# Constant bf16 products, read by nothing, between the TensorE work of token units 4 to 9

**Profile.** How to read it: one execution, slowest core, us unless ns; L and a number is a source line. 1 busy time by engine, 2 the same in 40 slices (tenths; PEclk the granted TensorE clock), 3 DMA queues, 4 the chain that set the end, 5 groups by cost and what they waited for, 6 DMA issues and landing times. The chain is left out here.

```text
span 5481.4 us, 130035 instructions
## 1 busy us (share of the span) xinstructions
PE 5209.1 (95%) x44960; PEld 2242.6 (41%) x44960; DVE 5004.0 (91%) x9738; ACT 4032.7 (74%) x4877; POOL 201.2 (4%) x152
## 2 busy tenths in 40 slices
PE   8787999999999999999999999999999999999667
PEld 5453444444443444444434444444433333332344
DVE  4698999999999999999999999999999999992388
ACT  3223787777787787777777777777877777778469
POOL 2111000000000000000000000000000000000132
PEclk8898999999999999999999999999999999999888
DMA  5576103003003003002021030030030000000431
GB/s 153 157 188 129 22 7 47 7 5 48 5 7 47 7 5 48 5 15 39 7 34 20 5 48 6 7 47 5 7 46 7 5 7 5 7 5 6 145 105 51
DMA packets 196971, 207.69 MB, mean 38 GB/s; under 512 B 59375, under 2 KB 174706, under 8 KB 196270
## 3 DMA queue, kind: packets, MB, share of 16 engines
q1 hardware_dynamic: 192754, 189.67, 16.5%
q10 hardware_dynamic: 3584, 9.64, 0.6%
HBM read 119.39 MB, written 79.23 MB: 36 GB/s over the span
## 5 line engine op out<-in xcount | busy, mean ns | idle before, releaser
L949 DVE TENSOR_REDUCE tile_max<-s_ps 128x1 f32<-128x512 f32 (+1 forms) x8092 | 4343.5, 613 | 88.9 <-PE s_ps L820 82.0
L925 ACT ACTIVATE P<-st_ps 128x896 f32<-128x896 f32 x4200 | 3623.7, 914 | 960.9 <-PE st_ps L830 958.2
L830 PE MATMUL st_ps<-A,B 64*128 64x448 bf16 x16800 | 2115.0, 350 | 6.8 <-issue 0.5
L839 PE MATMUL o_ps<-P,V 128*17 128x448 f32 x16800 | 1988.7, 545 | 4.5 <-ACT P L925 4.5
L820 PE MATMUL s_ps<-B,A 63*128 63x512 bf16 (+1 forms) x8092 | 1729.2, 357 | 59.3 <-DVE tile_max L949 31.9
L820 PEld LDWEIGHTS s_ps<-B,A 63*128 63x128 bf16 x8092 | 575.3, 93 | 1755.8 <-DVE tile_max L949 1532.8
L830 PEld LDWEIGHTS st_ps<-A,B 64*128 64x128 bf16 x16800 | 1110.4, 94 | 369.4 <-ACT P L925 154.1
L839 PEld LDWEIGHTS o_ps<-P,V 128*17 128x17 f32 x16800 | 278.0, 95 | 666.8 <-issue 650.7
L1283 POOL TENSOR_TENSOR h<-h,att 112x768 f32 (+1 forms) x28 | 50.6, 1809 | 4716.5 <-DVE att L1196 4684.5
L513 DVE TENSOR_REDUCE tile_max<-s_ps 128x1 f32<-128x448 f32 x308 | 174.7, 616 | 48.1 <-PE s_ps L381 47.5
L1192 DVE RECIPROCAL rec<-c_ps 112x48 f32<-112x48 f32 x28 | 12.6, 452 | 192.4 <-PE c_ps L1135 190.9
(11 more groups left out here) (122 smaller groups left out, 1542.1 us busy)
## 6 DMA issues: line engine op xcount, KB each, us to landing
qk_scratch<-parts SPq DMA_DIRECT2D x84, 336.0 KB, 2.3
B<-qk_scratch SPq DMA_DIRECT2D x288, 98.0 KB, 7.2
A<-qk_scratch SPq DMA_DIRECT2D x288, 98.0 KB, 6.5
ctx_scratch<-ctx_sb SPq DMA_DIRECT2D x84, 224.0 KB, 1.9
cx<-ctx_scratch SPq DMA_DIRECT2D x28, 672.0 KB, 5.3
v_scratch<-v_sb SPq DMA_DIRECT2D x28, 357.0 KB, 3.9
V<-v_scratch SPq DMA_DIRECT2D x12, 816.0 KB, 12.6
pe_sb<-in_pe SPq DMA_DIRECT2D x28, 336.0 KB, 4.7
```

What stands on the lines that cost most here:

```text
L830: return nc.tensor.matmul(st_ps[:, r, e, 0:TILE], B[g][at, r, s, k * CHUNK:(k + 1) * CHUNK], A[g][at, r, s, it * TILE:(it + 1) * TILE], st ...
L839: mm = nc.tensor.matmul(o_ps[32 * h:32 * h + VW, 0:TILE], V[g][:, k, h, :], P[:, (g + step) % PB, h // 2, h % 2, :], start=(k == 0), stop= ...
L925: nc.scalar.activation(P[:, (g + step) % PB, r, :, :], st_ps[:, r, :, 0:TILE], ACT.Exp).then_inc(p_done, 1)
L949: nc.vector.reduce_max(tile_max[p][:, e, r, k - PORTIONS[p][0], m:m + 1], s_ps[:, bk, 0:width], axis=AX.X).then_inc(s_read, 1)
```

**Timings so far.**

- Time, median of 3 runs: 5466.57 us (5466.54 to 5471.5)
- The profiled execution: its time, and its span: 5483.94 us, 5481.4 us
- Mean granted TensorE clock over the span: 0.974 of full
- PE, DVE, ACT busy over the span: 95%, 91%, 74%
- Token stage, last maximum: about 490 us after the start

**Task.**

```python
patches = x.reshape(B, C, h, P, w, P).transpose(0, 2, 4, 1, 3, 5).reshape(B, h * w, C * P * P)
h = jnp.einsum('bnk,dk->bnd', patches, Wm) + b + pe
n = _layernorm(h)
q, k, v = (split_heads(n @ W.T + b) for W, b in ((Wq, bq), (Wk, bk), (Wv, bv)))
scores = q @ k^T / sqrt(16) + chebyshev_bias(alphas)     # 12 heads, 3136 x 3136, each image
h = h + softmax(scores) @ v
h = h + ffn(layernorm(h))                                # quantised to 4 bits
```

**Modification.** A tile `ones` of constant bf16 ones is set once. A product of `ones` (128 x 128) with `ones` (128 x 448) goes into bank 1 of `s_ps`, which nothing reads before a later product overwrites it. It is issued in each of 19 slots of units 4 to 9, 114 in all, and before each odd one of the 25 small products of unit 4, 12 in all.

```diff
+        ones = sb("ones", [128, TILE], BF16)
...
+            def idle_product():
+
+                nc.tensor.matmul(s_ps[:, 1, 0:TILE], ones[:, 0:128], ones[:], start=True, stop=True)
+
...
                     for k in range(CHUNKS):
                         n = min(CHUNK, TOKENS - k * CHUNK)
+                        if k % 2:
+                            idle_product()
                         mm = nc.tensor.matmul(s_ps[0:n, 0, k * HEADS:(k + 1) * HEADS], br_sb[0:DEG, k * CHUNK:k * CHUNK + n],
...
                 def slot(j):
+                    if BIAS_UNITS <= u < FROM and j < SLOTS - 1:
+                        idle_product()
                     for t in slot_tiles(u, j):
...
-            pe_.wait_ge(ones_set, 4)
+            pe_.wait_ge(ones_set, 5)
...
             nc.vector.memset(v_sb[:], 1.0).then_inc(ones_set, 1)
+            nc.vector.memset(ones[:], 1.0).then_inc(ones_set, 1)
```

**After the run.** The kernel needs nearly the same time, 0.27% more.

With the change the kernel takes 5483.6 us (median of 10 runs, 5476.36 to 5488.35); in the same comparison the kernel before takes 5467.99 us (10 runs, 5464.68 to 5481.21). The ratio is 1.0027, with a 95% interval of 1.0018 to 1.0035: 15.6 us slower, 0.27% by that ratio. The span of the profiled execution is 5485.8 us, at a mean clock of 0.973.

The account below looks back on a forecast made before the run. TensorE, busy with fp32 products at a varying clock, was taken to bound units 4 to 9. Added products' cost and clock gain nearly cancel, unit 10 starts 1 to 3 us earlier: 5465 us, range 5456 to 5477.

Parts of the forecast that it names:

- One more product costs about 0.19 us at full clock and 0.37 at half; the small products carry 2.2 us more: Units 4 to 9: cost of added bf16 products, read from unit 10; a full unit grows 3.6 us, six units 21.
- If the clock holds in unit 4, the small products shrink by 3 us and the rest of the unit by 7: Unit 4: products among the small ones may keep the clock up, so it ends at about 100.7 instead of 105.3.
- Bf16 products in the slots bring the clock back sooner: After waits: clock back 5.5 us later in unit 10 with bf16 products, against 14 to 20 us in fp32 alone.
- Units 5 and 6 end inside the wait for the transfer, and the last wait moves along: Units 5 and 6 end at 128, inside the wait ending at 130.96; the 9.96 us wait follows unit 9's stores.
- The baseline: Units 4 to 9 as profiled before: 9.8 us a unit at 2.4 GHz, about 16 at 1.2, waits 5.76, 1.21, 9.96.
- The way to the other side: Units 4 to 9: clock ignores the products, unit 10 some 20 us late, 5487 us; slower by over 0.2%: 0.12.

**Why the prediction was wrong.**

The change made the kernel 15.6 us slower (5483.6 us against 5467.99). The forecast was 5465, with 5477 at the top of its range. **The main cause is the 12 bf16 products that went between the small products of unit 4**, whose stretch grew from 8.0 to 16.7 us with them. Two steps of the forecast failed there: the price of such a product, and the clock that was to hold. Kept alone, without any in the slots, they made the kernel 10.1 us slower (5480.77 against 5470.62, ratio 1.0015, 1.0006 to 1.0024). The 114 in the slots alone added 5.2 us (5475.81 against 5470.62), which is not clear of zero (0.9996 to 1.0014). The tile of ones without any product added nothing (5467.76 against 5470.62). Against that kernel, which was timed together with these two, the 12 products cost 13.0 us and the 114 in the slots 8.1; there the slots' cost is clear of the spread.

| kernel | time, us | against before, us | units 4 to 9, us | of these the small products, us | mean clock, units 4 to 9 |
|---|---|---|---|---|---|
| before, the profiled execution | | | 104.90 | 7.9 | 0.72 |
| tile only | 5467.76 | -2.9 | 96.64 | 8.0 | 0.79 |
| products in the slots only | 5475.81 | +5.2 | 104.29 | 8.5 | 0.88 |
| products among the small ones only | 5480.77 | +10.1 | 110.20 | 16.7 | 0.73 |
| the change | 5483.6 | +15.6 | 110.70 | 16.1 | 0.86 |

The last three columns are of one profiled execution each. Against the tile alone, units 4 to 9 grew by 7.7 us with the slots, 13.6 with the 12 products and 14.1 with the change, and the medians by 8.1, 13.0 and 15.8 (the last from another comparison), so the cost is in units 4 to 9. The two parts cost less together than their sum of 21 us: with the slots filled as well, the clock came back sooner. From the start of unit 10 to the end the executions took 5290.9 to 5299.5 us, in code that no edit touches. The two with products of 128 rows and 448 columns among the small ones were the longest (5298.4 and 5299.5), but those with 64 columns or with 6 rows took longer still (5300.8 and 5302.4) at medians near that of before, so this part says nothing of the change.

Point by point:

- **One more product costs about 0.19 us at full clock and 0.37 at half; the small products carry 2.2 us more.** This is the term that was mis-sized. The price was right in the slots, where the neighbours have 65 to 128 rows: each product took 0.19 us at full clock and 0.37 at half. A unit at full clock went from 9.84 to 12.82 us, 3.0 where 3.6 was forecast; most of the rest went under a wait of 0.36 us for VectorE that the forecast had left out. The price was wrong among the small products, which have 6 rows. There each added product cost 0.77 us at 1.2 GHz, 0.37 for its columns and 0.40 for the change from 6 rows to 128 and back. With the same 12 products at 6 rows the small products took 11.8 us instead of 16.7, and the time was level with the kernel before (ratio 1.0, 0.9986 to 1.0013). With 128 rows and 64 columns they also took 11.8. Weights for another number of rows were loaded only after the product was over, and not under it as between products of 6 rows. The Trainium skill, page "TensorEngine Tiling (Array Packing)", section "Key Properties", says that changing the tiling mode, and not just the tile, drains TensorE. The measured 0.40 us a group at 1.2 GHz fits that if products of 6 and of 128 rows run in different modes, which no run here shows. The price was read from unit 10, where no such neighbours stand.
- **If the clock holds in unit 4, the small products shrink by 3 us and the rest of the unit by 7.** It didn't hold. PEclk was 0.55 from 80 to 82 us with the products, and 0.52 with the tile alone. The clock fell 2.3 us into the small products with the change and 2.9 with the tile alone, and came back at 100.7 and 100.6. Unit 4 took 32.5 us instead of the 20.4 that the forecast gave it; 12 us of the miss are here. An estimate of the two shares: at full clock a group of one added and two small products took 0.83 us, so 12 of them and one small product would have taken about 10 us, where the forecast had 7.2 (7.97 - 3 + 2.2). The price is then about 3 of the 12 us, and the clock the other 9.
- **Bf16 products in the slots bring the clock back sooner.** Right. After the same fall the clock was back before 92 us with only the slots filled, and only after 100 with fp32 products alone, though TensorE was busy without a gap in both. At the first two waits for transfers each fall lasted 6.8 and 3.4 us with filled slots, and 6.8 to 17.1 us with empty ones. In units 5 to 9 of the changed kernel it was low only from 138.2 to 141.6, behind the wait of 2.39 us, and in the last wait, where TensorE stood idle. Those units took 78.2 us, 4 less than forecast. This gain didn't pay for the slots: with only the slots filled, units 4 to 9 took 104.29 us against 96.64 with the tile alone, 7.7 more for 114 products, and the medians differ by 8.1.
- **Units 5 and 6 end inside the wait for the transfer, and the last wait moves along.** Right in kind. The first wait shrank from 5.76 to 2.39 us and the second vanished; the last stayed at 9.65. (The forecast's own steps put the start of unit 10 1.5 to 4 us earlier, and not 1 to 3; the miss doesn't hang on that.)
- **The baseline.** The sum set the change against one profiled execution, whose units 4 to 9 took 104.90 us at a clock of 0.72. The kernel with the tile alone, the same work, took 96.64 at 0.79. The page before held the warning: the profiled execution took 5483.94 us and the median was 5466.57. Low clock that a run doesn't have can't be given back to it, so the gain was set too high even where the mechanism was right. The low stretch in unit 9, which makes most of the 8 us, is in three of the five traces with empty slots, so how often a run has it is open.
- **The way to the other side** was given as a clock that takes no notice, with 5487 us. The time was close to that, mostly by luck: among the small products the clock did take no notice, but in the slots it did, and the small products grew by 8 us where their columns at half clock come to 4.4 (12 times 0.37).

Not settled: the slots' cost, 5.2 us against the kernel before and 8.1 against the tile alone; why products of few and of many rows hold each other up; and why the clock stayed at 0.50 from 100 to 280 us when all 126 products used one row instead of 128 (5591.25 us). Those products bring fewer rows to the array and also 0.38 us of hold-up each, and the two were not tried apart.

**What to carry to other kernels.**

Before a product is put between others, compare the rows that they use, not only its columns: between 6-row products one of 128 rows cost 0.77 us at 1.2 GHz, twice the time of its columns, and the same one with 6 rows cost only that time. Filler that is meant to keep the clock up has to win back its own time, and here 114 products raised the clock of units 4 to 9 from 0.79 to 0.88 and still left them 7.7 us longer. When the profiled execution is well above the median, look for what it lost that a typical run doesn't, before counting that as something to be gained.

**What the runs showed of the hardware.**

- At a change between a product of 128 rows and one of 6, the next weights were loaded only after the product (0.38 us idle behind 448 columns, 0.07 behind 64); between products of 6 rows they were loaded under it. Changes between products of few rows (1 or 6) and of 65 or 128 rows cost time beyond the columns. At 1.2 GHz it was 0.38 to 0.40 us for each product put in between, there and back; at 2.4 GHz, among the small products of the change, the group took 0.83 us (79.01 to 79.84), against 0.55 (80.88 to 81.43) with 6 rows, so 0.28 more. Between products of 65 and 128 rows each added product took 0.19 us, and nothing on top.
- A fully busy TensorE isn't always given 2.4 GHz: with fp32 products back to back, small ones first, it stayed at 1.2 GHz for about 20 us with the tile alone (PE 4.00 of 4.00 us and PEclk 0.50 in stretch after stretch), and with one-row products between them for the whole of 180 us (PE 99.83 of 100.00 us, PEclk 0.50).
- Two executions of the same work differed by 8 us in units 4 to 9 (104.90 and 96.64 us), nearly all of it TensorE's busy time (86.89 and 78.92 us) at a mean clock of 0.72 and 0.79.
